# Graph network, second edge loop: the second radial layer ahead of the segment sums on TensorE

## The edit

In each step of the second edge loop PE does the four weight matmuls of group n-1 ahead of the four sum matmuls of group n-3. The waits of each block move with it; all other engines keep their programs.

```diff
@@ edge_loop_1, tensor engine, step(g, front, mid, late, tail)
                         pe.matmul(banks[0][0:S, :], rbf_w[:, 352:416], xs[g.slot][:, :], start=True, stop=True)\
                             .then_inc(hid_mm, 1)
-                    if tail:
-                        t = g.back(3)
-                        pe.wait_ge(mids, t.n + 1)
-                        pe.wait_ge(scaled, t.n + 1)
-                        pe.wait_ge(eq_made, t.n + 1)
-                        for j in range(TG):
-                            need(pe, row_out, 4 * t.n - 3 + j)
-                            pe.matmul(banks[3 + j][:, 0:AGG1], eq[t.slot][:, j, :], mid_[t.slot][:, j, :],
-                                      start=True, stop=True).then_inc(summed, 1)
                     if mid:
                         m = g.back(1)
                         pe.wait_ge(hid_made, m.n + 1)
                         need(pe, mids, m.n)
                         ...
+                    if tail:
+                        t = g.back(3)
+                        pe.wait_ge(mids, t.n + 1)
+                        pe.wait_ge(scaled, t.n + 1)
+                        pe.wait_ge(eq_made, t.n + 1)
+                        for j in range(TG):
+                            need(pe, row_out, 4 * t.n - 3 + j)
+                            pe.matmul(banks[3 + j][:, 0:AGG1], eq[t.slot][:, j, :], mid_[t.slot][:, j, :],
+                                      start=True, stop=True).then_inc(summed, 1)
```

## The computation

```python
h = silu(edge_scalars @ (Wfc1 / sqrt(16)))        # (edges, 64)   first radial layer
w = h @ (Wfc2 / sqrt(64))                         # (edges, 192)  second radial layer
w0, w1, w2, w3 = w[:, :64], w[:, 64:128], w[:, 128:160], w[:, 160:192]
e0, e1 = f0[edge_src], f1[edge_src]               # gathered rows of the source node
sh0, sh1 = edge_attr_sh[:, :1], edge_attr_sh[:, 1:4]
mid0 = w0 * e0 * sh0
mid1 = w3 * einsum('eum,em->eu', e1, sh1) / sqrt(3.0)
mid2 = w1[:, :, None] * e0[:, :, None] * sh1[:, None, :]
mid3 = w2[:, :, None] * e1 * sh0[:, :, None]
# then the mean of the mids over the edges of each destination (segment sums), and node matmuls
```

## Baseline

| what | value |
|---|---|
| time, median of 3 runs | 9,644.29 us (9,642.92 to 9,651.67) |
| profiled execution, its own time | 9,656.92 us |
| its span | 9,655.1 us |
| busy in the whole span: PE, DVE, ACT, POOL | 81%, 85%, 64%, 72% |
| busy in 8000 to 8200 us (200 us): PE, DVE, ACT, POOL | 174.50, 163.81, 110.28, 144.37 us |
| granted clock of PE and DMA share there | 0.89, 0.80 |
| means, 7200 to 9100 us: ACT copy L1644, scaling L1653, tanh L1636 | 484, 336, 590 ns |
| the same: DVE `hid` L1602, last product L1625 | 672, 953 ns |

### Its profile

How to read it: one execution, slowest core, us unless ns; L and a number is a source line. 1 busy time by engine, 2 the same in 40 slices (tenths; PEclk the granted TensorE clock), 3 DMA queues, 4 the chain that set the end, 5 groups by cost and what they waited for, 6 DMA issues and landing times. The chain is left out here.

```text
span 9655.1 us, 210338 instructions
## 1 busy us (share of the span) xinstructions
PE 7781.2 (81%) x44834; PEld 6117.1 (63%) x45249; DVE 8198.7 (85%) x20796; ACT 6189.2 (64%) x18922; POOL 6920.8 (72%) x5685
## 2 busy tenths in 40 slices
PE   0838888888888888888888888499888888888845
PEld 0527777777777777777777777344455555555535
DVE  2559999999999999999999999555788888888845
ACT  2428888888888888888888888322555555555521
POOL 0478888888888888888888888341677777777756
PEclk9999999999999999999999999655888998999977
DMA  5324444444444444444444444311777887888753
GB/s 191 102 74 107 108 108 107 109 107 108 109 107 109 108 107 110 107 108 108 107 110 107 108 109 107 94 51 32 229 252 255 260 259 255 262 255 256 255 144 95
DMA packets 1028439, 1374.36 MB, mean 142 GB/s; under 512 B 258787, under 2 KB 714726, under 8 KB 1026342
## 3 DMA queue, kind: packets, MB, share of 16 engines
q0 software_dynamic: 268480, 460.88, 19.8%
q1 hardware_dynamic: 416998, 440.01, 15.7%
q10 hardware_dynamic: 342912, 472.92, 13.6%
HBM read 843.14 MB, written 529.96 MB: 142 GB/s over the span
## 5 line engine op out<-in xcount | busy, mean ns | idle before, releaser
L693 POOL DMA_INDIRECT feat_d<-dst_table,e_pack x1664 | 2445.1, 1469 | 507.0 <-issue 507.0
L1570 POOL DMA_INDIRECT m_gs<-conv_table,m_pack x1664 | 1810.4, 1088 | 804.9 <-issue 590.8
L693 POOL DMA_INDIRECT feat<-src_table,e_pack x1664 | 1995.0, 1199 | 516.6 <-issue 501.1
L1681 PE MATMUL bank<-m_mid,m_eq 128*128 128x384 f32 x3328 | 1394.5, 570 | 0.0
L1681 PEld LDWEIGHTS bank<-m_mid,m_eq 128*128 128x128 f32 x3328 | 693.3, 219 | 533.0 <-issue 279.8
L943 PE MATMUL bank<-ha,eq 128*128 128x164 f32 x3328 | 646.0, 343 | 397.6 <-issue 395.2
L1020 PE MATMUL bank<-ident,stg 128*128 128x128 f32 (+1 forms) x4992 | 743.8, 308 | 265.2 <-DVE stg L733 265.2
L914 ACT ACTIVATE st<-bank 128x512 f32<-128x512 f32 (+1 forms) x1248 | 668.6, 592 | 421.1 <-PE bank L1020 343.0
L1003 PE MATMUL bank<-W,prods 96*128 96x160 f32 x3328 | 841.1, 334 | 64.4 <-ACT av L898 55.7
L1653 ACT ACTIVATE m_mid<-m_u,m_pack 128x64 f32<-128x64 f32 x1664 | 442.5, 336 | 696.7 <-DVE m_u L1611 664.6
L1644 ACT ACTIVATE m_orow<-bank 128x384 f32<-128x384 f32 x1664 | 718.0, 484 | 263.5 <-PE bank L1681 254.9
(11 more groups left out here) (300 smaller groups left out, 20858.8 us busy)
## 6 DMA issues: line engine op xcount, KB each, us to landing
agg<-m_orow ACTq DMA_DIRECT2D x832, 384.0 KB
agg<-orow ACTq DMA_DIRECT2D x416, 336.0 KB
e_drow<-in_dst_flat SPq DMA_DIRECT2D x416, 256.0 KB
m_drow<-in_dst_flat SPq DMA_DIRECT2D x416, 256.0 KB
e_xs<-rbf_parts SPq DMA_DIRECT2D x832, 48.0 KB
m_xs<-rbf_parts SPq DMA_DIRECT2D x832, 48.0 KB
feat<-src_table,e_pack POOLq DMA_INDIRECT x1664
feat_d<-dst_table,e_pack POOLq DMA_INDIRECT x1664
```

What stands on the lines that cost most here:

```text
L693: pool.indirect_dma_start(out=out[:, j, 0:D], out_offset=None, in_=table, in_offset=bass.IndirectOffsetOnAxis(ap=idx[s][:, col + j:col + j ...
L1570: pool.indirect_dma_start(out=gs[s][:, j, :], out_offset=None, in_=conv_table, in_offset=bass.IndirectOffsetOnAxis(ap=idx[s][:, j:j + 1], ...
L1681: pe.matmul(banks[3 + j][:, 0:AGG1], eq[t.slot][:, j, :], mid_[t.slot][:, j, :], start=True, stop=True).then_inc(summed, 1)
```

## Expected

With 3.35 us of sums off the late-load chain, the second edge loop falls to POOL's 5.55 us, taken as 5.65 with jitter: (5.94 - 5.65) x 416 = 120 us saved, 9,525 us, range 9,440 to 9,630.

## Measured

The edit saved 0.61% of the run time.

The changed kernel takes 9,589.41 us (median of 4 runs, 9,581.06 to 9,591.6); the kernel before took 9,643.6 us in the same comparison (4 runs). The ratio is 0.9939, with a 95% interval of 0.9926 to 0.9952. The profiled execution has a span of 9,579.2 us, 75.9 us less than the one of before. The medians lie closer together, 54 us, as the profiled execution of before took 13.3 us more than its median and that of the changed kernel 8.4 us less; what is read from the two traces holds for these two executions.

The account below looks back on a forecast made before the run.

Parts of the forecast that it names:

- one loop: Second edge loop: a chain over three groups; taking 3.35 us of sums off it is worth up to 1.1 us per group.
- its example: Second edge loop: SyncE's load issued at 8007.49 us, after DVE ends a group at 8003.14, was said to land late.
- 0.10 us for jitter: Second edge loop: the loads keep some jitter, so 5.65 us per group was taken, where POOL's limit is 5.55 us.
- another case of the forecast: POOL's gathers lengthen as the DMA rings fill; the gain melts to nothing without a loss; 0.11 for within 0.2%.
- The second limit of the forecast: Second edge loop: ACT's copies wait for later sums, scalings and tanh behind them; about 11 us for two groups, 5.5 each.
- The strongest case against the forecast: Each tanh stands behind four late ACT copies and DVE waits every group: 6.1 us period, 9,710 us; 0.12 for slower.

## Looking back

### Why the prediction was right on the cause and wrong on the size

The forecast was 9,525 us, with a range of 9,440 to 9,630; measured were 9,589.41 us. The time lies in the range and on the side that was forecast, but 54 us were saved where 120 were promised. The kernel gained because the sums no longer stand between a late load and DVE, which waited 248.2 us for the weights and now 0.5 us. It gained no more because POOL, with 5.55 us of gathers and steps between them in 5.94 us per group, was close behind: now the loop runs at 5.75 us, and POOL takes 5.48 us of it.

**The cause of the gain, a late load with 3 us of sums behind it, was right.** The forecast read one loop: destination rows that land late, the hidden matmul, the sums, the weights, DVE's last products, the next load. The change took the sums off it. Both waits are of 7200 to 9100 us. With the old order and the destination rows loaded only for the first four groups, DVE waited 28.6 us for the weights; with the old order, all loads and a memset added to POOL it waited 172.0 us (both in 1800 us, and POOL full in both). So the sums stand in DVE's way where a load is late. The load that the forecast gave as its example was not one of these: issued at 8007.49 us, it was there when PE came to it at 8013.06 us. The step at 8002.09 us, where PE had waited 2.06 us, shows the loop as it was described.

**What took the rest of the gain is POOL, which does the gathers: its limit was named, the time it stands still was sized too low.** The forecast put POOL's four gathers at 5.55 us per group, added 0.10 us for jitter, and took 5.65 us. Measured were 5.75 us: 4 x (1.070 + 0.30) = 5.48 us for the gathers and 0.27 us in which POOL stands still. The step that failed is the term for the time in which POOL stands still between its gathers: 0.10 us where it is 0.27 us. The gathers themselves came out slightly shorter. They did not lengthen, as another case of the forecast had it: 1.087 us before, 1.070 us after. Times 416 groups the 0.10 us between 5.65 and 5.75 is 42 us of the 64 us missing. The other 22 us are the distance between the two profiled executions and the medians: by the profiled pair the gain is 76 us. The forecast took a limit for a pace. What POOL's stalls came with is shown by taking the later loads of the destination rows away: POOL then stood still for 0.6% of the time, and the changed kernel ran at 5.56 us per group, 9,498.8 us. Whether it was the place of that load behind four others or its bytes stays open. The change did not cure the late loads: PE's wait for them went from 240.6 to 86.1 us, and not to nothing.

**That POOL is the cap was shown from two sides.** Times in us:

| edit, made to both orders | sums first | weights first | the order is worth |
|---|---|---|---|
| none | 9,643.6 | 9,589.4 | 54 |
| two of four gathers left out | 9,548.7 | 9,407.6 | 141 |
| memset of 0.544 us on POOL per group | 9,676.2 | 9,665.7 | 10.5 |
| destination rows loaded for the first four groups only | 9,512.5 | 9,498.8 | 13.7 |

With half of the gathers the same change was worth 2.6 times as much. With the memset both orders ran at 5.96 us per group, of which POOL's instructions and the steps between them take 5.90 us. In the last row POOL is full in both orders too, at 5.58 and 5.56 us, so its 13.7 us do not tell what the order is worth by itself. The wait did not vanish from DVE but moved: 248.2 us for the weights became 203.5 us for the gathers.

**The second limit of the forecast, ACT's order at 5.5 us per group, was wrong.** It added up ACT's late copies, its scalings and the tanh behind them with the work that waits for it. With half the gathers the changed kernel ran at 5.33 us per group with that very order, and DVE waited 73.7 us in 1800 for the tanh. The sum took PE's sums at their mean of 3.35 us per group, which had the slow ones after PE's stalls in it; without a stall they take 2.85 us, and with that the same sum gives 5.2 us. The strongest case against the forecast, each tanh late and 9,710 us, rested on the same sum and did not come: in the changed kernel DVE waits for the tanh 56 times in 330 groups, 52.9 us.

**The clock was left out.** A 2 us stall of PE in the kernel before was followed by 4 us at a granted clock of 0.56 to 0.59, mostly 1.2 GHz, and the sums behind it took 4.37 us instead of 2.85 us. So there a late load cost the old order its own delay and 1.5 us more on the same chain. Between 7200 and 9100 us the sums' mean went from 570 to 531 ns per matmul and the granted clock from 0.90 to 0.96, with the waits shorter. The Trainium skill, in "TensorE: Matmul & The Clock Gate", section "What's actually happening", tells of a gate that passes a part of the clock's pulses by how busy PE has been of late; the trace agrees. In the changed order those slow matmuls are mostly off DVE's path. How much of the 54 us is clock and how much is order was not measured apart.

### What to carry to other kernels

When one program order puts work that the waiting engine has no need of between a late input and that engine, move it behind; but price the move by the next engine's occupancy, stalls included, and not by the time taken off the chain. POOL, busy or issuing for 93% of the loop before, left 0.39 us of 5.94 in all, of which the change gave 0.12 us back. The same reordering was worth 141 us with POOL at half its gathers and 10 us with POOL full.

What is worth doing next changes with the order. With the sums first, leaving out the later loads of the destination rows took 131 us off and leaving out half the gathers 95 us; with the weights first it was 91 and 182 us. Both edits leave work out that the result needs, so they show how much hangs on each, and not what a kernel with a better load or cheaper gathers would gain.

### What the runs showed of the hardware

- An indirect gather of 128 rows of 640 bytes holds POOL 0.951 us at the least, 0.959 us in the median and 1.739 us at the most, with 0.30 us from one to the next. The long ones raise the mean to 1.07 us, and in no kernel with all four gathers was it below that. The "GPSIMD Engine Reference" of the Trainium skill, section "Specifications", says that VectorE instructions with two SBUF inputs contend for the SBUF interface that both share. The trace of the changed kernel agrees in part. Of its gathers between 7200 and 9000 us, the 213 that began while DVE ran nothing took 0.96 us in the mean, and the 272 that began during `hid` or a product L1611, which read one input from PSUM, took 0.96 us too. The 179 that began during the comparison L1595 took 1.24 us and the 139 that began during the last product L1625 took 1.41 us; both instructions have two inputs in SBUF. But the 164 that began during the 0.27 us of L1619, which also has two, took 0.96 us. No run changed these instructions of DVE, so that they lengthen the gathers is read from the coincidence alone. By these means it is some (1.07 - 0.96) x 4 = 0.44 us of POOL's 5.48 us per group, an estimate. Below, a gather that began with the comparison took 1.48 us, and one that began 0.08 us ahead of the last product 1.00 us:

```profile
8004.36 0.68 DVE L1595 TENSOR_TENSOR m_eq<-m_drow,m_pack 128x512 f32<-128x512 int32 x1
...
8004.39 1.48 POOL L1570 DMA_INDIRECT m_gs<-conv_table,m_pack  x1 [0.34 <-issue]
...
8007.44 1.00 POOL L1570 DMA_INDIRECT m_gs<-conv_table,m_pack  x1 [0.30 <-issue]
8007.52 0.95 DVE L1625 TENSOR_TENSOR m_mid<-m_u,m_pack 128x768 f32<-128x768 f32 x1
```

- Behind a single wait of 2.06 us in PE's stream the granted clock was 0.56 and 0.59 for 4 us, in a loop where PE is otherwise busy 87% of the time. Not each wait was followed by slow sums: in the changed kernel PE waited 1.05 us up to 7997.95 us, and the sums behind that took 2.85 us.
